# Keys and values of 24 head pairs projected in earlier stages, for the second and fourth cross attention of a four-layer decoder

## The edit

For pairs 0 to 23 of L1x and of L3x, TensorE projects keys and values together into a bank of psO (`project_early`), and ScalarE copies them into 512 columns for each pair of the weight region wA (`keep_early`). For L1x this is done in L0f: 8 pairs right behind the last expert tile, and 2 behind each batch's tail. For L3x it is done in L3a, 3 pairs in each batch, between the projection of the next batch and the batch's own context matmul. In the cross attentions those pairs keep only the query projection among the fills. The region wA is needed longer, so the expert weights of L2f and L3f are loaded once pair 23 of L1x and of L3x has been weighed; before, they were loaded after the tails of L0f and L2f.

```diff
--- before.py
+++ after.py
@@ -111,7 +111,10 @@
 REGION_W = {"wL0a": 384, "wL1a": 1024, "wL2a": 512, "wL2x": 512, "wL3a": 512, "wL1x": 2048,
             "wB": 4096, "wA": 12288}
 
-FREED_BY = {"L1f": "L0x", "L3x": "L1f", "L2f": "L0f", "L3f": "L2f"}
+FREED_BY = {"L1f": "L0x", "L3x": "L1f", "L2f": "L1x", "L3f": "L3x"}
+
+EARLY = 24
+EARLY_FOR = {"L0f": "L1x", "L3a": "L3x"}
 
 
 AHEAD = 4
@@ -149,7 +152,8 @@
                     J = a["H"] // 2
                     for p in range(J):
                         put(layer, b * J + p - AHEAD, ("qk", b, p))
-                        put(layer, b * J + p - AHEAD, ("v", b, p))
+                        if layer not in EARLY_FOR.values() or b * J + p >= EARLY:
+                            put(layer, b * J + p - AHEAD, ("v", b, p))
                     put(layer, (b + 1) * J + 2, ("wo", b))
                     put(layer, (b + 1) * J + 7, ("tail", b))
                     continue
@@ -234,6 +238,8 @@
             n_exp += B * len(FFN[l]["chunks"])
 
 
+    early = lambda layer, n: layer in EARLY_FOR.values() and n < EARLY
+    early0 = {l: EARLY * i for i, l in enumerate(EARLY_FOR.values())}
     wide_v = [k for k in order if k[1][0] == "v" and ATT[k[0]]["dh"] == 64]
     evicted = {k: i + 1 for i, k in enumerate(sorted(wide_v, key=order.get))}
     moved, n_moved = {}, 0
@@ -380,14 +386,19 @@
 
         set_of = lambda z: ((psS[0], psS[1]), (psT[0], psT[1]))[z % 2]
 
+        def early_pair(n):
+            return W["wA"][:, 512 * n:512 * n + 512]
+
         def q_pair(g):
             return qz[:, 512 * (g % RING):512 * (g % RING) + 256]
 
-        def k_pair(g):
-            return qz[:, 512 * (g % RING) + 256:512 * (g % RING) + 512]
-
-        def v_pair(g):
-            return v_sb[:, 256 * (g % RING):256 * (g % RING) + 256]
+        def k_pair(layer, n):
+            g = pair0[layer] + n
+            return early_pair(n)[:, 0:256] if early(layer, n) else qz[:, 512 * (g % RING) + 256:512 * (g % RING) + 512]
+
+        def v_pair(layer, n):
+            g = pair0[layer] + n
+            return early_pair(n)[:, 256:512] if early(layer, n) else v_sb[:, 256 * (g % RING):256 * (g % RING) + 256]
 
         def out_pair(b, p):
 
@@ -439,6 +450,8 @@
         s_side_full = sem("s_side_full")
         s_side_done = sem("s_side_done")
         s_vevict = sem("s_vevict")
+        s_early_full = sem("s_early_full")
+        s_early_done = sem("s_early_done")
         s_pair_qk = sem("s_pair_qk")
         s_pair_max = sem("s_pair_max")
         s_pair_exp = sem("s_pair_exp")
@@ -577,9 +590,9 @@
                     sp.wait_ge(s_bias_zero, 1)
                     for part in (0, 64, 96):
                         sp.dma_start(bias_raw[part:part + 1, :], d["rows"]).then_inc(s_load["bias"], 16)
-            def keep_rows(layer):
+            def keep_rows(layer, batches=range(B)):
                 kept_view = d["kept_" + layer].rearrange("(n p) d -> p n d", p=P)
-                for b in range(B):
+                for b in batches:
                     sp.wait_ge(s_xn, B * LAYERS.index(layer) + b + 1)
                     sp.dma_start(kept_view[:, T * b:T * b + T, :], xn[:, :, :]).then_inc(s_xn_kept, 16)
 
@@ -598,15 +611,21 @@
                 if l not in FREED_BY:
                     continue
                 prev = FREED_BY[l]
-                if prev == "L0f":
+                if l == "L2f":
                     bring_back("L0f")
-                sp.wait_ge(s_side_done, moved[(prev, ("tail", B - 1))])
+                if l == "L3f":
+                    keep_rows("L3f", range(0, 2))
+                if prev in early0:
+
+                    sp.wait_ge(s_pair_pv, pair0[prev] + EARLY)
+                else:
+                    sp.wait_ge(s_side_done, moved[(prev, ("tail", B - 1))])
                 for k in WEIGHTS:
                     if k.startswith(l + "_"):
                         region, at, n, r = WEIGHTS[k]
                         sp.dma_start(W[region][0:r, at:at + n], d[k]).then_inc(s_load[l], 16)
             o_view = out.rearrange("(n p) d -> p n d", p=P)
-            keep_rows("L3f")
+            keep_rows("L3f", range(2, B))
             bring_back("L3f")
             for b in range(B):
                 sp.wait_ge(s_final, B * SORTED.index("L3f") + b + 1)
@@ -873,8 +892,12 @@
                     nxt = LAYERS[0] if layer == "init" else LAYERS[LAYERS.index(layer) + 1]
                     ins = copy(xT(nxt)[:, S * b:S * b + S], m[:, 0:256])
                 elif kind == "qk" and ATT[layer]["dh"] == 64:
-                    at = 512 * ((pair0[layer] + b * (ATT[layer]["H"] // 2) + item[2]) % RING)
-                    ins = copy(qz[:, at:at + 512], m[:, :])
+                    n = b * (ATT[layer]["H"] // 2) + item[2]
+                    at = 512 * ((pair0[layer] + n) % RING)
+                    if early(layer, n):
+                        ins = copy(qz[:, at:at + 256], m[:, 0:256])
+                    else:
+                        ins = copy(qz[:, at:at + 512], m[:, :])
                 elif kind == "qk":
                     if b >= 2:
 
@@ -935,6 +958,12 @@
                     ins = copy(lg[:, :, 0:E], m[:, 0:NT * E].rearrange("p (n e) -> p n e", n=NT))
                 ins.then_inc(s_side_done, 1)
 
+            def keep_early(layer, n):
+
+                e = early0[layer] + n
+                act.wait_ge(s_early_full, e + 1)
+                copy(early_pair(n), psO[n % 2][:, :]).then_inc(s_early_done, 1)
+
             def moves(layer, step, late=None):
                 for item in sched.get((layer, step), ()):
                     if late is None or late == (item[0] in LATE):
@@ -1104,8 +1133,14 @@
                                 a_.activation(sk_l[:, 0:24], sk_uv, ACT.Ln).then_inc(s_sk_act, 1)
                     if layer in SORTED:
                         chosen_experts(layer)
+                        if layer == "L0f":
+                            for n in range(8):
+                                keep_early("L1x", n)
                         for n in range(-1, B * len(FFN[layer]["chunks"]) + 4):
                             moves(layer, n)
+                            if layer == "L0f" and n >= 8 and n % 8 == 3:
+                                keep_early("L1x", n // 8 * 2 + 6)
+                                keep_early("L1x", n // 8 * 2 + 7)
                         continue
                     experts(layer)
                 elif layer == "L1f":
@@ -1161,6 +1196,9 @@
 
                                     act.wait_ge(s_ctx3, b)
                                 copy(va3[:, t, 0:128], psS[t][:, 256:384]).then_inc(s_v3, 1)
+                        if 0 <= b < B:
+                            for i in range(3):
+                                keep_early("L3x", 3 * b + i)
                         moves(layer, b)
 
 
@@ -1201,8 +1239,9 @@
                     dh64 = ATT[layer]["dh"] == 64
                     at = 128 * item[2] if dh64 else 0
                     src = xT(layer) if layer == "L0a" else ctxT[:, :]
-                    mm(m[:, 0:256], w(layer, "wq")[:, at:at + 128], xT(layer)[:, S * b:S * b + S], start=True, stop=True)
-                    ins = mm(m[:, 256:512], w(layer, "wk")[:, at:at + 128], src[:, S * b:S * b + S], start=True, stop=True)
+                    ins = mm(m[:, 0:256], w(layer, "wq")[:, at:at + 128], xT(layer)[:, S * b:S * b + S], start=True, stop=True)
+                    if not (dh64 and early(layer, b * (ATT[layer]["H"] // 2) + item[2])):
+                        ins = mm(m[:, 256:512], w(layer, "wk")[:, at:at + 128], src[:, S * b:S * b + S], start=True, stop=True)
                 elif kind == "q":
                     ins = mm(m[:, 0:256], w(layer, "wq"), xT(layer)[:, S * b:S * b + S], start=True, stop=True)
                 elif kind == "k":
@@ -1292,6 +1331,21 @@
                         ins = mm(m[:, E * n:E * n + E], xT(layer)[:, P * n:P * n + P], gw[:, at:at + E], start=True, stop=True)
                 ins.then_inc(s_side_full, 1)
 
+            def project_early(layer, n):
+
+                e, J = early0[layer] + n, ATT[layer]["H"] // 2
+                b, at = n // J, 128 * (n % J)
+                if n == 0:
+                    pe.wait_ge(s_load[layer], n_loads(layer))
+                if n >= 2:
+                    pe.wait_ge(s_early_done, e - 1)
+                m = psO[n % 2]
+                mm(m[:, 0:256], w(layer, "wk")[:, at:at + 128], ctxT[:, S * b:S * b + S], start=True, stop=True)
+                for kt in range(2):
+                    ins = mm(m[:, 256 + P * kt:384 + P * kt], ctxT[:, S * b + P * kt:S * b + P * kt + P], w(layer, "wv")[:, at:at + 128],
+                             start=True, stop=True)
+                ins.then_inc(s_early_full, 1)
+
             def fills(layer, step, late=None):
                 for item in sched.get((layer, step), ()):
                     if late is None or late == (item[0] in LATE):
@@ -1307,10 +1361,12 @@
 
                         pe.wait_ge(s_pair_exp, 2 * g)
```

(23 more changed lines are left out.)

## The program it belongs to

```python
x = x + _L0_attn_ref(...)     # L0a
x = x + _L0_xattn_ref(...)    # L0x
x = x + _L0_ffn_ref(...)      # L0f, experts
x = x + _L1_attn_ref(...)     # L1a, a recurrent layer
x = x + _L1_xattn_ref(_layernorm(x), ctx, Wq, Wk, Wv, Wout, bout)   # L1x
...
x = x + _L3_attn_ref(...)     # L3a, attention by groups of features
x = x + _L3_xattn_ref(_layernorm(x), ctx, w_q, w_k, w_v, w_o, b_o)  # L3x
x = x + _L3_ffn_ref(...)      # L3f, experts

def _L3_xattn_ref(x, context, w_q, w_k, w_v, w_o, b_o):   # _L1_xattn_ref is the same with 8 heads
    q = x @ w_q; k = context @ w_k; v = context @ w_v      # then split into heads of 64
    attn = softmax(einsum('bhid,bhjd->bhij', q, k) * SCALE)
    out = einsum('bhij,bhjd->bhid', attn, v)
    return out @ w_o + b_o
```

## Where the time went without the edit

| | before |
|---|---|
| time, median of 3 | 2618.16 us (2617.96 to 2623.47) |
| profiled execution, its time / its span | 2617.18 us / 2615.4 us |
| granted TensorE clock, mean | 0.917 of full |
| TensorE busy | 2231.2 us (85%) |
| VectorE busy | 1589.9 us (61%) |
| ScalarE busy | 1217.5 us (47%) |
| GpSimd busy | 792.1 us (30%) |

### One profiled run, no edit

How to read it: one execution, slowest core, us unless ns; L and a number is a source line. 1 busy time by engine, 2 the same in 40 slices (tenths; PEclk the granted TensorE clock), 3 DMA queues, 4 the chain that set the end, 5 groups by cost and what they waited for, 6 DMA issues and landing times. The chain is left out here.

```text
span 2615.4 us, 48588 instructions
## 1 busy us (share of the span) xinstructions
PE 2231.2 (85%) x16173; PEld 1688.4 (65%) x16173; DVE 1589.9 (61%) x4329; ACT 1217.5 (47%) x3526; POOL 792.1 (30%) x1458
## 2 busy tenths in 40 slices
PE   5989799996876898898999799789965999993497
PEld 4666577774654676887777566578844677773264
DVE  3777566565345565676666577578865565664523
ACT  2667465662223564223766577522221555651132
POOL 2111355342651342233010466400000333330154
PEclk9999799998898998999999799889986999996698
DMA  5000000001121000000000000000020000000012
GB/s 177 2 1 1 1 3 6 3 6 67 42 72 55 2 1 1 1 2 29 2 2 2 1 2 2 1 1 1 1 97 0 1 5 4 5 3 5 11 42 78
DMA packets 28312, 48.24 MB, mean 18 GB/s; under 512 B 4786, under 2 KB 21634, under 8 KB 26818
## 3 DMA queue, kind: packets, MB, share of 16 engines
q1 hardware_dynamic: 22948, 34.63, 3.9%
q0 software_dynamic: 5120, 10.50, 1.3%
HBM read 36.72 MB, written 8.42 MB: 17 GB/s over the span
## 5 line engine op out<-in xcount | busy, mean ns | idle before, releaser
L737 POOL TENSOR_SCALAR prob<-prob,share 128x256 f32<-128x256 f32 x640 | 294.0, 478 | 484.3 <-DVE share L2154 484.3
L955 ACT ACTIVATE prob<-psS,peak 128x256 f32<-128x256 f32 x640 | 294.4, 472 | 246.7 <-DVE peak L2130 246.7
L665 POOL TENSOR_TENSOR rstd<-ve,mhalf 128x2 f32<-128x2 f32 x104 | 72.6, 698 | 718.2 <-DVE ve L1761 718.1
L1174 PEld LDWEIGHTS psT<-ident,prob 128*128 128x128 f32 x2048 | 229.5, 145 | 91.0 <-issue 77.5
L1174 PE MATMUL psT<-ident,prob 128*128 128x128 f32 x2048 | 286.9, 285 | 0.6 <-ACT probT L860 0.6
L2130 DVE TENSOR_REDUCE peak<-psS 128x2 f32<-128x512 f32 x320 | 206.1, 686 | 129.6 <-PE psS L1313 129.6
L1313 PE MATMUL psS<-qz 64*128 64x256 f32 x1280 | 181.5, 402 | 8.9 <-ACT prob L955 8.9
L1341 PE MATMUL psO<-probT,kv 128*64 128x256 f32 x1280 | 173.4, 392 | 5.7 <-DVE probT L2161 5.7
L860 ACT ACTIVATE probT<-psT 128x512 f32<-128x512 f32 x256 | 153.4, 599 | 14.4 <-PE psT L1174 13.1
L2161 DVE COPY probT<-psT 128x512 f32<-128x512 f32 x160 | 110.5, 691 | 64.5 <-PE psT L1174 64.5
L860 ACT ACTIVATE kv<-psM 128x128 f32<-128x128 f32 (+2 forms) x128 | 40.3, 315 | 220.2 <-PE psM L1174 191.6
(11 more groups left out here) (441 smaller groups left out, 5475.5 us busy)
## 6 DMA issues: line engine op xcount, KB each, us to landing
wA<-in_L0f_up SPq DMA_DIRECT2D x1, 2048.0 KB, 16.3
wA<-in_L0f_down SPq DMA_DIRECT2D x1, 2048.0 KB, 20.8
wA<-in_L0f_b SPq DMA_DIRECT2D x1, 2048.0 KB, 7.3
wA<-in_L3f_gate SPq DMA_DIRECT2D x1, 2048.0 KB, 7.7
wA<-in_L3f_up SPq DMA_DIRECT2D x1, 2048.0 KB, 12.2
wA<-in_L3f_down SPq DMA_DIRECT2D x1, 2048.0 KB, 16.6
wB<-in_L1f_w SPq DMA_DIRECT2D x3, 512.0 KB, 8.7
wA<-in_L2f_gate SPq DMA_DIRECT2D x1, 1152.0 KB, 4.9
```

What stands on the lines that cost most here:

```text
L665: g.tensor_tensor(rstd[:, :], ve[:, :], mhalf[:, :], ALU.pow).then_inc(s_rstd, 1)
L737: ins = g_.tensor_scalar(z, z, share[:, 2 * (g % 2) + i, t:t + 1], 1.0, ALU.mult, ALU.mult)
L955: ins = a_.activation(prob[:, 2 * (g % 2) + i, 256 * t:256 * t + 256], psS[i][:, 256 * t:256 * t + 256], ACT.Exp, bias=peak[:, i, t:t + 1] ...
L1174: return nc.tensor.transpose(out_, in_, ident[:, :])
```

## Measured

New time over old: 0.9888, so faster.

| | before | after |
|---|---|---|
| time, median of 4 | 2620.02 us (2617.96 to 2623.47) | 2591.81 us (2587.2 to 2593.57) |
| ratio, 95% interval | | 0.9888 (0.987 to 0.9906) |
| span of the profiled execution | 2615.4 us | 2590.5 us |

A forecast was written before the change was run, and what follows sets the result against it. TensorE was taken to set the pace in L1x and L3x, until the step falls from 4.61 us to the score loop's 3.81 us. 2618 - 40 + 11 = 2589 us, range 2574 to 2607 us.

The forecast's parts named there:

- 40 us off: In L1x and L3x: 20 steps a layer at 0.80 us less give 16 us, four early fills 4 us; two layers.
- 11 us back: Cost in the receiving stages: 1 us in L0f's tail, and 1.2 us a batch, 10 us in all, in L3a.
- The way to the other side: L3a stays at lower clock, batches delayed some 4 us (32 us), L0f's tail slowed 12 us: about 2622 us; slower 0.06.

## Afterwards

### Why the prediction was right

Predicted were 2589 us (2574 to 2607), as 40 us off and 11 us back; measured were 2591.81 us, with 35.4 us off and 7.0 us back (0.92 and 7.97 us in the two receiving stages, less 1.90 us in the layer between them, which was not foretold). The mechanism was right, and both sizes were too large, by 4.6 and 4.0 us. That the sum is only 3 us off is in part luck, because these errors cancel.

The main cause of the 28 us: for 24 pairs of heads in each of two cross attentions, TensorE no longer issues the key and value matmuls in the step that it limits. The step fell from 4.61 to 3.87 us, which took 17.9 us off the second layer's cross attention and 17.5 us off the fourth's; L3a gave 8.0 us back. With those matmuls alone issued again, the rest of the change left in, the two stages were back at 169.4 and 332.8 us and the kernel took 2621.28 us, 0.1% more than before; with ScalarE's and VectorE's copies put back in these stages and no matmul, it stayed at 2590.45 us.

**The step falls to the loop, not by the full work.** The prediction said that a step without 0.97 us of key and value work would not shrink to TensorE's 3.64 us but to the 3.81 us in which scores followed scores at the end of the stage, where nothing was left to project. This held: 3.87 us, with the chain going from scores to maximum to exponentials to the next scores, and the weight loads of the scores waiting about 0.3 us in each step for the last exponential. One size was off: the 0.97 us holds 0.10 us that did not go away with the keys and values. Issued again, they took 0.87 us of the step (0.43 and 0.44 us), so TensorE alone would need 4.61 - 0.87 = 3.74 us, not 3.64. Of the 0.87 us removed, 0.74 us came off the step, and the loop kept 0.13 us.

A reader who goes by TensorE's busy share would hardly see that wait: in 2050 to 2065 us of the changed kernel the matmuls are busy for 14.71 of 15 us, and the weight loads for 9.05 us. In 2060 to 2075 us of the kernel before, where TensorE never waits, it is 15.00 and 10.99 us. The Trainium skill, page "Perfetto Trace Analysis", section "Identifying the Most-Contended Engine", says that the matmul busy share is not a good measure of how close TensorE is to its roofline, and names the weight loads' busy share among the measures to use instead; this trace agrees, since the first share fell from 100% to 98% and the second from 73% to 60%. What part of the second fall is the other mix of matmuls is not shown.

**Forty us off: 35.4 measured.** This term was somewhat too large, and the traces say where. The prediction counted 20 steps a layer at 0.80 us and four fills, worth 4 us, ahead of the first scores. In the fourth layer three fills, not four, stand ahead of the first scores, and the first two steps had run at 3.87 us even before, since no weighing or transposing was there yet. The next 19 steps, two of them with an output projection, went from 95.33 to 80.86 us, 0.76 us a step, 14.5 us together. Ahead of them, from the first fill to the third pair's scores, the time went from 15.06 to 11.95 us: 4.5 us less filling, and 1.4 us given back because the first scores then ran at the lower clock level (the first took 2.06 us, before 1.11 us; 4.82 and 4.30 us for the first two steps instead of 3.87 and 3.88). That makes 17.6 us where 20 had been said.

**The tail of the first expert layer costs nearly nothing.** Foretold 1 us, measured 0.92 us. TensorE had been idle there while rows came back from HBM; eight projections ran in that gap, and the other sixteen between the batches' transposes. A by-product was not foretold: TensorE came out of the tail at the upper clock level, and the first matmuls of the recurrent layer behind it took 1.03 us for four records; before, they had taken 2.05 us. First the kernel before, then the changed one:

```profile
799.36 2.05 PE L1614 MATMUL psS<-xTs,wL1a 128*128 128x256 f32 x4 [0.57 <-ACT xTs L860]
```

```profile
802.65 1.03 PE L1679 MATMUL psS<-xTs,wL1a 128*128 128x256 f32 x4
```

That layer became 1.9 us shorter, all of it in its first 14 us (from its first matmul to the first input matmul of its third batch 12.13 us, before 14.03 us). The Trainium skill, page "TensorE: Matmul & The Clock Gate", section "What's actually happening", says that the throttled clock is the default and that activity releases it; the two rows agree, 2.05 us after a mostly idle tail and 1.03 us after a busy one.

**L3a gives back 8 us, in the main for the reason stated.** The prediction said 1.2 us a batch, 10 us in all, because a batch's third projection needs a bank that ScalarE empties only behind its last value copy, with the context matmul queued behind. Measured: 7.97 us for the stage. With nothing changed but that copy, put ahead of ScalarE's second exponential, L3a went from 117.81 to 110.69 us and the kernel to 2582.82 us, so the reason stated makes 7 us.

That the 24 projections then cost only 0.85 us (110.69 against 109.84 us without them) is a balance of two things that the prediction did not name. The last batch has no such copy to wait for; there the three projections lay on the path themselves, for 4.34 us in the changed kernel (2005.13 to 2009.47 us), and the end of the stage became 3.75 us longer, 3.6 us with the copy moved. The batches ahead of it, with the copy moved, took 2.8 us less than before the change. The granted clock of the stage had risen, from 0.61 to 0.71 before to 0.73 to 0.80 with the copy moved; that this is the cause was not tested by itself.

**The way to the other side did not come about.** It needed L3a to stay near 1.2 GHz with 4 us of delay a batch, and the tail of L0f to slow down. In both stages the granted clock rose with the added work, to 0.96 in the tail (from 0.66) and to between 0.77 and 0.83 in L3a (from between 0.61 and 0.71). Only the last batch of L3a was delayed by about as much as that.

Left open: 2.4 us more ahead of the change's first instruction, and 1.2 us more behind its last. The first lies within what the same code showed from trace to trace (4.8 us); the second is in all five traces taken after the change and its variants (252.86 to 254.14 us behind the last output projection of L3x, against 251.76 us in the one trace of before), also where the fourth layer has no early pairs. Its cause is open.

### What to carry to other kernels

Work that does not depend on the stage's own input can leave a stage that TensorE limits for an earlier one in which TensorE waits; what it gains is read from a step of the same loop that lacks this work, not from the work's own duration. Before such work goes into another stage, look at who empties its buffer: with two banks, the third piece waits for a copy, and where that copy stands in the copying engine's program decides whether the stage's own chain waits too. Here one copy, moved ahead of one exponential, was worth 7 us of the 8 us that the receiving stage had lost. Look also at the receiving stage's last round: where no further work of its own hides the added pieces, nearly their full time is lost (3.75 us for 4.34 us of projections here).

### What the runs showed of the hardware

In two stages the granted clock rose when work was put into their gaps: from 0.66 to 0.96 in 760 to 800 us, and in L3a from 0.71, 0.63 and 0.61 to 0.77, 0.83 and 0.83 in three stretches. The next stage can gain by it: behind the fuller tail of L0f four matmul records took 1.03 us that had taken 2.05 us.

The other way round, L3x begins at the lower clock level in both kernels (the queries of the first fill took 1.19 us, those of later fills 0.70 us). With 7.31 us of fills ahead of them its first scores ran at the upper level (1.11 us); with the fills cut to 2.83 us they ran at the lower one (2.06 us), and the first two steps took 4.82 and 4.30 us instead of 3.87 and 3.88 us.
